# Value matmuls of two weight groups at every second group, in a fused attention and mixture-of-experts kernel

### What is the reference?

```python
qkv = x @ W_attn.T + b_attn                     # 16 heads of 8 channels
q, k = q * f, k * f                             # a factor by position and channel
att = einsum('bhqd,bhkd->bhqk', q, k) / sqrt(8)
att = softmax(where(causal, att, min))
y = einsum('bhqk,bhkd->bhqd', att, v)           # the value product
x = layernorm(x + (y @ W_proj.T + b_proj))
# mixture of experts: 8 experts, two for each row, 128 -> 512 -> 128 with relu
x = layernorm(x + moe(x))
```

### Which lines change?

Even groups get no value matmuls of their own. At each odd group, at the same place among its fills as before, those of two groups are issued in succession: the one three groups back and the one two groups back. So even groups' values come one group later, and odd groups' come where they did. The waits of each `values` call are the same.

```diff
                     if k % 2:
                         fill_exp(u, q, g, k)
-                    if k == min(VALUES_AFTER, FILLS[g] - 1):
-                        if g >= LAG:
-                            values(u, q, g - LAG)
-                        elif not (isinstance(b, int) and b == 0 and q == 0):
-                            values(u - 1, (q - 1) % 4, NG - LAG + g)
+                    if g % 2 == 1 and k == min(VALUES_AFTER, FILLS[g] - 1):
+                        for late in (g - LAG - 1, g - LAG):
+                            if late >= 0:
+                                values(u, q, late)
+                            elif not (isinstance(b, int) and b == 0 and q == 0):
+                                values(u - 1, (q - 1) % 4, NG + late)
                 for after, job in SIDE[q]:
```

### What does the profiler show before the change?

How to read it: one execution, slowest core, us unless ns; L and a number is a source line. 1 busy time by engine, 2 the same in 40 slices (tenths; PEclk the granted TensorE clock), 3 DMA queues, 4 the chain that set the end, 5 groups by cost and what they waited for, 6 DMA issues and landing times. The chain is left out here.

```text
span 792.9 us, 16375 instructions
## 1 busy us (share of the span) xinstructions
PE 679.9 (86%) x5614; PEld 435.1 (55%) x5614; DVE 543.5 (69%) x1462; ACT 447.4 (56%) x942; POOL 295.2 (37%) x391
## 2 busy tenths in 40 slices
PE   3899999799999999999989999999512999999920
PEld 2565555455545555554555554543311999999920
DVE  5888888589998888998878899840440344444435
ACT  3017677466676776667767667687200555555506
POOL 6011242212223644124553221373261345545555
PEclk8559999799999999999999999999755999999975
DMA  3415215404302542330551430010144987787234
GB/s 101 79 30 85 63 20 70 76 3 65 121 5 39 103 65 43 70 94 6 82 104 28 72 95 1 4 40 14 43 138 124 321 234 232 221 227 225 74 141 181
DMA packets 53897, 74.12 MB, mean 93 GB/s; under 512 B 8109, under 2 KB 38575, under 8 KB 53824
## 3 DMA queue, kind: packets, MB, share of 16 engines
q1 hardware_dynamic: 47456, 61.56, 32.3%
q0 software_dynamic: 4544, 8.47, 3.4%
q10 hardware_dynamic: 1824, 3.15, 1.2%
HBM read 41.78 MB, written 14.76 MB: 71 GB/s over the span
## 5 line engine op out<-in xcount | busy, mean ns | idle before, releaser
L656 ACT ACTIVATE pt<-ring_exp 128x512 f32<-128x512 f32 (+2 forms) x640 | 318.9, 558 | 198.4 <-PE ring_exp L1074 194.8
L742 DVE TENSOR_REDUCE neg<-ring_max 128x1 f32<-128x512 f32 (+3 forms) x640 | 369.9, 629 | 54.6 <-PE ring_max L1058 37.8
L1053 PE MATMUL ring_max<-k_st,q_st 62*128 62x512 f32 (+3 forms) x768 | 268.6, 434 | 13.7 <-DMA k_st<-qk 8.3
L1074 PE MATMUL ring_exp<-q_st,k_st 64*128 64x512 f32 (+3 forms) x768 | 243.8, 412 | 7.7 <-DMA q_st<-shift_t 5.5
L1053 PEld LDWEIGHTS ring_max<-k_st,q_st 62*128 62x128 f32 x768 | 134.6, 197 | 98.8 <-DVE neg L742 81.2
L1090 PE MATMUL o_bank<-pt,v_aug 128*32 128x512 f32 (+3 forms) x1536 | 166.6, 506 | 10.2 <-issue 9.1
L1074 PEld LDWEIGHTS ring_exp<-q_st,k_st 64*128 64x128 f32 x768 | 127.6, 189 | 70.6 <-ACT pt L656 44.6
L551 POOL TENSOR_SCALAR_AFFINE_SELECT pt<-pt 128x512 f32<-128x512 f32 x128 | 81.4, 637 | 190.3 <-ACT pt L656 185.2
L1058 PE MATMUL ring_max<-mask_r,mask_l 64*128 64x64 bf16 x1024 | 111.9, 202 | 0.0
L1332 POOL DMA_INDIRECT y_dram<-y_gated,dest_i x78 | 76.7, 983 | 81.4 <-DVE y_gated L1424 69.5
L1370 ACT ACTIVATE hid<-hp,w 128x256 f32<-128x256 f32 x156 | 65.4, 470 | 22.4 <-PE hp L1484 21.4
(11 more groups left out here) (134 smaller groups left out, 461.3 us busy)
## 6 DMA issues: line engine op xcount, KB each, us to landing
w<-in_w_all SPq DMA_DIRECT2D x39, 578.0 KB, 4.5
xin<-rows_dram SPq DMA_DIRECT2D x39, 130.0 KB, 3.0
rows<-x_dram SPq DMA_DIRECT2D x16, 256.0 KB, 3.8
q_st<-high SPq DMA_DIRECT2D x60, 64.0 KB
k_st<-high SPq DMA_DIRECT2D x60, 64.0 KB
q_st<-qk SPq DMA_DIRECT2D x60, 64.0 KB
k_st<-qk SPq DMA_DIRECT2D x60, 64.0 KB
x_res<-in_x SPq DMA_DIRECT2D x4, 512.0 KB, 4.1
```

Source lines behind the costliest of these rows:

```text
L656: act.activation(pt[:, slot, head_slice(heads), 0:w], ring_exp[(FILL0[g] + k) % RING_EXP][:, 0:len(heads) * w] .rearrange("p (h w) -> p h ...
L742: dve.tensor_reduce(neg[:, q % 2, piece, head_slice(heads), i], ring_max[n % RING_MAX][:, 0:len(heads) * w].rearrange("p (h w) -> p h w", ...
L1053: last = pe.matmul(out, q_st[rows, q, h // 2, P * i:P * (i + 1)], k_st[rows, q, h // 2, k0:k0 + w], start=True, stop=not diag)
L1074: last = pe.matmul(ring_exp[s % RING_EXP][:, place * w:(place + 1) * w], k_st[rows, q, h // 2, P * j:P * (j + 1)], q_st[rows, q, h // 2, q ...
```

### What were the times without the change?

| | |
|---|---|
| time, median of 3 | 795.44 us (793.77 to 804.99) |
| the profiled execution's own time | 794.78 us |
| its span | 792.9 us |
| TensorE matmul (PE) busy | 679.9 us, 86% |
| VectorE (DVE) busy | 543.5 us, 69% |
| ScalarE (ACT) busy | 447.4 us, 56% |
| GpSimd (POOL) busy | 295.2 us, 37% |

### Did it help?

Run time went up by 5.2%.

The change makes the kernel slower: 837.21 us against 794.69 us (medians of four runs each), ratio 1.0524 (95% interval 1.0473 to 1.0574). The profiled execution took 833.69 us, its span is 831.9 us.

What follows compares the result with a forecast made beforehand. The prediction took TensorE to bound the attention, with VectorE close behind. Fewer changes (10 to 19 us) and removed waits (up to 21 us) made a gross 30 us, a third kept: 10 us, so 785 us, 8 times in 10 between 768 and 799.

Steps and rivals of the forecast that it cites:

- TensorE sets the pace, at full granted clock: In the attention, TensorE was busy 136 of 140 us at full clock, VectorE 125, so TensorE sets the pace narrowly.
- Fewer changes between scores and values give back 10 to 19 us, 0.10 to 0.20 us each: On TensorE in the attention, 96 fewer value batches each save a guessed 0.10 to 0.20 us: 10 to 19 us.
- The first batch of a chunk no longer waits for the copied bank, up to 21 us: Groups 0 and 4: 32 first value batches come a group later, removing TensorE waits of 0.65 us, up to 21 us.
- VectorE runs dry because a double batch lasts as long as its three banks, up to 25 us, and a third of the gain remains: Wide double batches (2.0 us) against three banks (1.9 us): VectorE starves, up to 25 us; 10 of 30 us gain kept.
- The slower outcome that was allowed for, 810 us: VectorE as true limit, starving 0.4 us at 64 wide double batches: about 810 us; slower by over 2%, chance 0.17.

### Why was the prediction wrong?

**The main cause.** The kernel was forecast at 785 us, a little faster, and took 837 us. The loss has two parts of about the same size. Both come with the even groups that were left without value matmuls. The first is TensorE's clock. TensorE waits more (40.7 us of idle in the attention, before 21.6), and the granted clock is at 1.2 GHz for 66.1 us of the attention, before 20.9. A whole run has 48.5 us more of it (means 199.0 and 150.5). What a microsecond at that clock costs is seen in runs of one and the same kernel: 0.39 us over the 20 runs before and 0.41 over the four of the change (0.21 to 0.43 in the variants that were run, a few runs each). Half the clock can cost at most 0.5, where TensorE sets the pace throughout. So the clock makes 19 to 24 of the 40 us by which the mean span grew, an estimate. A second way gives the same: the attention goes through 16 units (one batch and a quarter of the heads each), and the seven that both profiled executions ran wholly at full clock became 1.1 to 1.3 us longer. At that rate 19 of the attention's 38.3 us are not the clock, and 20 us are, for 45.2 us more at the lower clock. The Trainium skill, page "TensorE: Matmul & The Clock Gate", section "HAM oscillation — how this bites in real kernels", prices time at half clock at half of itself. The figures of these two kernels lie a little under it, at 0.39 to 0.44.

**What shows that the clock is a cause and not a companion.** With every score matmul after the first fill of the even groups issued twice, the changed kernel had 504 useless matmuls more and took 822.9 us instead of 837.2. The time at the lower clock in the attention went from 66.1 to 9.4 us. Work that is only added shortens nothing by itself, and in the seven units that ran at full clock with and without the repeats it did cost time, 0.6 to 1.1 us each. The last unit, at the lower clock for 20.5 us without the repeats and not at all with them, went from 36.6 to 29.4 us. The kernel didn't come back to the time before, as the repeats cost some 14 us by that rate and the waits' own part stays.

**The second part, 15 to 21 us, is an uneven order.** A wide group (512 queries, four fills) gives VectorE some 2.4 us of reductions (in succession they start 0.60 us apart). Before, TensorE spent that time on scores and one value batch of 0.99 us. After, in an even group it has only scores and waits for VectorE: 22.0 us of such waits in the attention, before 3.0, and 18.2 of them in even groups. With only the narrow values moved, so that two of the twelve groups of a unit had none, 12.1 of 14.4 us of such waits fell in just these two. In the odd group TensorE has two batches, and VectorE waits: its idle time before reductions rose from 54.6 to 93.3 us. It has only three banks to work ahead with; that more banks would even this out was not tried. With VectorE reducing half as much, the loss fell from some 40 us to 18 (781.2 to 799.3 us), so VectorE's pace is a part of it. ScalarE's exponentials may pace the even groups too (a fill takes 562 ns), which was only read from the traces. How these 15 to 21 us divide further wasn't settled.

Point by point:

- *TensorE sets the pace, at full granted clock.* This was read rightly from the rows, but the clock was then carried over to a kernel in which TensorE waits more. This is the step that failed, and the largest: the sum had no term for it, and it was worth 19 to 24 us. The sum also had no term for TensorE waiting in the even groups, where its idle time grew.
- *Fewer changes between scores and values give back 10 to 19 us, 0.10 to 0.20 us each.* The size was a guess and came out right: 1.85 us for two wide batches in succession against twice 1.00 us by the medians of the traces, 0.14 us for a pair, some 13 us for 96. It was lost in the waits that came with it.
- *The first batch of a chunk no longer waits for the copied bank, up to 21 us.* Oversized and not gained. There were 15 such waits with 9.1 us, not 32 of 0.65 us, and they moved: the transposes of the copied bank come at the end of the same group and then waited for the same copy, 10.3 us in 15 waits.
- *VectorE runs dry because a double batch lasts as long as its three banks, up to 25 us, and a third of the gain remains.* The warning named the right engine, and VectorE did stand idle more, but the loss doesn't need the double batch. With the two batches kept apart by score fills the kernel took 839.3 us, no better than with them together. With only the two narrow pairs, 0.8 us long, it took 823.3 us. What hurts is the group left without value matmuls.
- *The slower outcome that was allowed for, 810 us.* It had only VectorE's starvation in it. TensorE's waiting and the clock together make 837.

The delay by itself wasn't the cause of the change's loss as far as the runs go: with all groups' values one group later, one batch each, the kernel took 812.0 us, and its trace shows transposes that wait 20.6 us for a bank copied a group later, which the change doesn't do. In the changed kernel no exponentials waited for a weight slot. A kernel with the delay and no later copy wasn't run.

### What carries over to other kernels?

Work that keeps an engine busy while its consumers catch up can be worth more where it lies than the switches that it costs: two value batches in one place saved 0.14 us a pair, and left the groups without them with waits of 0.4 to 0.5 us. Before TensorE's work is bunched, compare group by group what it has to do with what its consumers take, with only as many banks between them as there are. And where TensorE runs at full clock with few waits, price every new wait also by what the clock may do: here 19 us more of idle came with 45 us more at half clock.

### What did the hardware show that was not expected?

- The clock fell although TensorE's gaps were short. In the changed attention the profile has 111 gaps, one of 2.63 us and none other over 0.77 us; those over 0.3 us were 69 with 36.2 us, before 24 with 17.2 us.
- The sum of the gaps doesn't tell the clock. With the batches kept apart the gaps were 29.8 us, less than the change's 40.7, and the time at the lower clock 94.4 us, more than its 66.1. What sets it wasn't settled. Busy time doesn't tell it either: in the last unit of the changed kernel TensorE's rows cover 33.46 of 36.60 us, at a mean clock of 0.72.
- One kernel's time follows the clock from run to run: before, 137.8 to 161.9 us at the lower clock with spans of 790.8 to 801.3 us. Most of the spread of its times goes with it.
- More matmuls made a kernel faster: 14 us less for 504 more.
- Two value batches in succession save the same 0.14 us whatever their widths (pairs of 512 + 512, 512 + 384 and 256 + 128 columns).
